# Turned inputs, degrees counted on TensorE, and permutations as single-record transposes in a graph-network kernel

## What was changed

adj, w1 and w2 reach the chip transposed, so the six transposes of the weights on TensorE and their copies on ScalarE go. One comparison for a group writes the nonzeros of the transposed adj as ones (`nzT`). A product of ones with `nzT` gives every row's degree on all partitions, and a product of `nzT` with a column of ones gives it down the partitions; both have the tie-breaking term added by a further product. The three permutation products and the turn of hsum are issued as transposes.

```diff
@@ PLACE @@
-    dve_deg=[-16, -13, 3, 27], pe_key=[-16, -14, 7, 31], dve_place=[-14, -13, 7, 31],
+    dve_nzT=[-16, -13, 3, 27], pe_key=[-16, -14, 7, 31], dve_place=[-14, -13, 7, 31],
...
-W1_AT, W2_AT = -15, -2
...
-        adj_v = adj.rearrange("b n j -> n b j")
+        adj_v = adj_turned.rearrange("b j n -> j b n")
...
-            sp.dma_start(w1_in[:, :, :], w1.rearrange("l o c -> o l c")).then_inc(w1_loaded, 16)
+            sp.dma_start(w1T[:, :, :], w1_turned).then_inc(w1_loaded, 16)
...
-            sp.dma_start(w2_in[:, :, :], w2.rearrange("l o c -> o l c")).then_inc(w_in, 16)
+            sp.dma_start(w2T[:, :, :], w2_turned).then_inc(w_in, 16)
...
@@ TensorE @@
-            def w1_step():
-
-                pe.wait_ge(ident_in, 16)
-                pe.wait_ge(w1_loaded, 16)
-                claim("PM", "w1")
-                for l in range(LAYERS):
-                    for half in range(2):
-                        i = 2 * l + half
-                        last = nc.tensor.transpose(PM[:, 128 * i:128 * i + 128], w1_in[:, l, D * half:D * half + D], ident)
-                last.then_inc(written["PM"], 1)
-
-            def w2_step():
...
             def key_step(c):
 
                 all_of, columns = span(c)
-                pe.wait_ge(diag_ok, all_of.stop)
+                pe.wait_ge(nzT_ok, c + 1)
                 claim("PA", ("key", c))
-                mm(PA[:, 0:columns], onesb, degdiag[:, all_of, :], start=True, stop=False)
+                mm(PA[:, 0:columns], onesb, nzT[:, all_of, :], start=True, stop=False)
                 ties = tiediag.rearrange("p (a i) -> p a i", a=1).broadcast_to((128, len(GROUPS[c]), 128))
-                mm(PA[:, 0:columns], onesb, ties, start=False, stop=True).then_inc(written["PA"], 1)
+                mm(PA[:, 0:columns], onesb, ties, start=False, stop=True)
+                for i, g in enumerate(GROUPS[c]):
+                    own = PA[:, columns + i:columns + i + 1]
+                    mm(own, nzT[:, g, :], onesb[:, 0:1], start=False, stop=False, skip_group_check=True)
+                    last = mm(own, tiediag, onesb[:, 0:1], start=False, stop=True, skip_group_check=True)
+                last.then_inc(written["PA"], 1)
...
-                    last = mm(PA[:, 128 * i:128 * i + 128], x_in[:, g, :], perm[:, g, :], start=True, stop=True)
+                    last = mm(PA[:, 128 * i:128 * i + 128], x_in[:, g, :], perm[:, g, :], start=True, stop=True, is_transpose=True)
...
-                    last = mm(PB[:, 128 * i:128 * i + 128], adj_in[:, g, :], perm[:, g, :], start=True, stop=True)
+                    last = mm(PB[:, 128 * i:128 * i + 128], adj_in[:, g, :], perm[:, g, :], start=True, stop=True, is_transpose=True)
...
-                    last = mm(PB[:, 128 * i:128 * i + 128], perm[:, g, :], adj1[:, g, :], start=True, stop=True)
+                    last = mm(PB[:, 128 * i:128 * i + 128], adj1[:, g, :], perm[:, g, :], start=True, stop=True, is_transpose=True)
...
-                    mm(PM[:, 0:128], hsum[:, g, :], ident, start=True, stop=False)
+                    mm(PM[:, 0:128], hsum[:, g, :], ident, start=True, stop=False, is_transpose=True)
...
@@ VectorE @@
-            def deg_step(c):
+            def nzT_step(c):
 
                 all_of, _ = span(c)
                 dve.wait_ge(adj_loaded[load_of[all_of.stop - 1]], 16)
-                for g in GROUPS[c]:
-                    last = V.tensor_scalar(junk[:, 0, g, :], adj_in[:, g, :], 0.0, None, ALU.not_equal, ALU.add,
-                                           accum_out=deg[:, g:g + 1])
-                last.then_inc(deg_ok, 1)
-                dve.wait_ge(deg_ok, c + 1)
-                if c == 0:
-                    dve.wait_ge(bits_in, 16)
-                for g in GROUPS[c]:
-                    V.tensor_scalar(degdiag[:, g, :], identb, deg[:, g:g + 1], None, ALU.mult).then_inc(diag_ok, 1)
+                V.tensor_scalar(nzT[:, all_of, :], adj_in[:, all_of, :], 0.0, None, ALU.not_equal).then_inc(nzT_ok, 1)
+
+            def place_step(c):
+
+                dve.wait_ge(written["PA"], number("PA", ("key", c)))
                 if c == 0:
                     dve.wait_ge(order_in, 16)
-                V.tensor_scalar(key[:, all_of], deg[:, all_of], tie, None, ALU.add).then_inc(key_ok, 1)
-
-            def place_step(c):
-
-                dve.wait_ge(written["PA"], number("PA", ("key", c)))
-                dve.wait_ge(key_ok, c + 1)
+                _, columns = span(c)
                 for i, g in enumerate(GROUPS[c]):
-                    last = V.tensor_scalar(junk[:, 1, g, :], PA[:, 128 * i:128 * i + 128], key[:, g:g + 1], None,
-                                           ALU.is_gt, ALU.add, accum_out=place[:, g:g + 1])
+                    last = V.tensor_scalar(junk[:, 1, g, :], PA[:, 128 * i:128 * i + 128], PA[:, columns + i:columns + i + 1],
+                                           None, ALU.is_gt, ALU.add, accum_out=place[:, g:g + 1])
                 last.then_inc(read["PA"], 1)
...
@@ kernel @@
+    w1 = _np.asarray(inputs['L0_gnn_w1']).reshape(LAYERS, D, 2, D).transpose(3, 0, 2, 1).reshape(D, LAYERS, 2 * D)
+    w2 = _np.asarray(inputs['L0_gnn_w2']).transpose(2, 0, 1)
+    turned = [('adj_turned', _np.asarray(inputs['adj']).swapaxes(1, 2)), ('w1_turned', w1), ('w2_turned', w2)]
```

More of the change, by code:

```diff
@@ L168, in constants, with gnn_kernel @@
             np.concatenate([bits(a) for a in b], 1))
-def gnn_kernel(nc, x, adj, w1, b1, w2, b2, cf, cb, out):
+def gnn_kernel(nc, x, adj, b1, b2, adj_turned, w1_turned, w2_turned, cf, cb, out):
     f32, bf16, u16 = mybir.dt.float32, mybir.dt.bfloat16, mybir.dt.uint16
@@ L195, in gnn_kernel @@
         pick, every = [CB[:, SMALL_B + i * SLOTS:SMALL_B + (i + 1) * SLOTS].rearrange("p (n e) -> p n e", e=128) for i in (2, 1)]
-        w1_in = sb("w1_in", [128, LAYERS, 2 * D])
-        w2_in = sb("w2_in", [128, LAYERS, D])
         w1T = sb("w1T", [128, LAYERS, 2 * D])
@@ L212, in gnn_kernel @@
         junk = sb("junk", [128, 3, GRAPHS, 128], bf16)
-        deg = sb("deg", [128, GRAPHS])
-        key = sb("key", [128, GRAPHS])
         place = sb("place", [128, GRAPHS])
-        degdiag = sb("degdiag", [128, GRAPHS, 128], bf16)
+        nzT = sb("nzT", [128, GRAPHS, 128], bf16)
         perm = sb("perm", [128, GRAPHS, 128])
@@ L272, in gnn_kernel @@
         uv_done, z_done, sum_done, count_done = [sem(f"pe_{s}") for s in "uv z sum count".split()]
-        wT_ok, uvhi_ok, uvmid_ok, root_ok, table_ok = [sem(f"act_{s}") for s in "wT uvhi uvmid root table".split()]
+        uvhi_ok, uvmid_ok, root_ok, table_ok = [sem(f"act_{s}") for s in "uvhi uvmid root table".split()]
         m_ok = [sem(f"act_m{q}") for q in range(QUADS)]
-        (deg_ok, key_ok, diag_ok, perm_ok, nz_ok, take_ok, uvrest_ok, ones_ok, warm_ok, last_mlo_ok, sT_ok,
+        (nzT_ok, perm_ok, nz_ok, take_ok, uvrest_ok, ones_ok, warm_ok, last_mlo_ok, sT_ok,
          norm_ok, quarter_ok, outs_ok, overs_ok, some_ok,
          flag_ok) = [sem(f"dve_{s}") for s in (
-            "deg key diag perm nz take uvrest ones warm last_mlo sT norm quarter outs overs some flag".split())]
+            "nzT perm nz take uvrest ones warm last_mlo sT norm quarter outs overs some flag".split())]
         mrest_ok = [sem(f"dve_mrest{q}") for q in range(SPLIT_QUADS)]
@@ L512, in uv_step @@
                 if k == 0:
-                    pe.wait_ge(read["PM"], number("PM", "w1"))
+                    pe.wait_ge(w1_loaded, 16)
                 if k:
@@ L586, in msg_step @@
                 pe.wait_ge(sT_ok, k + 1)
+                if k == 0:
+                    pe.wait_ge(w_in, 48)
                 if l == 0:
@@ L604, in prepare @@
                 for c in due("pe_index", n): index_step(c)
-                if n == W1_AT: w1_step()
-                if n == W2_AT: w2_step()
                 keep_warm(WARM_AT.get(n, 0))
@@ L727, in prepare @@
                 for c in due("act_rowsum", n): rowsum_copy(c)
[L728 to L731, removed]
                 for c in norms_due("act_root", n): root_step(c)
@@ L1014, in prepare @@
             def prepare(n):
-                for c in due("dve_deg", n): deg_step(c)
+                for c in due("dve_nzT", n): nzT_step(c)
                 for c in due("dve_place", n): place_step(c)
@@ L1109, in _ @@
                     general(b)
-_INS = ['x', 'adj', 'L0_gnn_w1', 'L0_gnn_b1', 'L0_gnn_w2', 'L0_gnn_b2']
+_INS = ['x', 'adj', 'L0_gnn_b1', 'L0_gnn_b2']
 def kernel(**inputs):
@@ L1123 @@
     args, per_core = [], [dict() for _ in range(CORES)]
-    for name, a in [(n, inputs[n]) for n in _INS] + [('tables_f32', cf), ('tables_bf16', cb)]:
+    w1 = _np.asarray(inputs['L0_gnn_w1']).reshape(LAYERS, D, 2, D).transpose(3, 0, 2, 1).reshape(D, LAYERS, 2 * D)
+    w2 = _np.asarray(inputs['L0_gnn_w2']).transpose(2, 0, 1)
+    turned = [('adj_turned', _np.asarray(inputs['adj']).swapaxes(1, 2)), ('w1_turned', w1), ('w2_turned', w2)]
```

(3 more changed lines are left out.)

## The computation

```python
h = x                                    # (64, 128 nodes, 128)
for l in range(2):
    ai = einsum('bnd,od->bno', h, w1[l][:, :128])
    aj = einsum('bnd,od->bno', h, w1[l][:, 128:])
    m = relu(ai[:, :, None, :] + aj[:, None, :, :] + b1[l])
    m = einsum('bijd,od->bijo', m, w2[l]) + b2[l]
    h = h + (m * adj[..., None]).sum(axis=2)
out = layernorm(x + h)                   # over the last axis, eps 1e-5
```

## Where the time went without the edit

| | before |
|---|---|
| time, median | 134.09 us |
| span of the profiled execution | 132.2 us |
| TensorE products (PE) | 109.9 us, 83% of the span |
| TensorE weight loads (PEld) | 102.9 us, 78% |
| VectorE (DVE) | 95.6 us, 72% |
| GpSimd (POOL) | 70.6 us, 53% |
| ScalarE (ACT) | 49.1 us, 37% |
| chain that ended last, VectorE / TensorE | 39% / 32% |
| VectorE busy from 12 to 30 us | 17.2 us of 18 |
| VectorE busy from 40 to 60 us | 19.6 us of 20 |
| TensorE busy from 24 to 30 us | 3.1 us of 6 |
| TensorE busy from 40 to 60 us | 18.3 us of 20 |
| TensorE busy from 60 to 120 us | 56.5 us of 60 |

### Profiler output for the unedited kernel

How to read it: one execution, slowest core, us unless ns; L and a number is a source line. 1 busy time by engine, 2 the same in 40 slices (tenths; PEclk the granted TensorE clock), 3 DMA queues, 4 the chain that set the end, 5 groups by cost and what they waited for, 6 DMA issues and landing times.

```text
span 132.2 us, 4059 instructions; the slowest of 8 cores (129.4 to 132.2 us)
## 1 busy us (share of the span) xinstructions
PE 109.9 (83%) x1593; PEld 102.9 (78%) x1593; DVE 95.6 (72%) x317; ACT 49.1 (37%) x116; POOL 70.6 (53%) x90
## 2 busy tenths in 40 slices
PE   6698889919989989968999978999699999986300
PEld 7586589918979989957999968999699999976200
DVE  1458999992999999994267997697448678659600
ACT  3024453513544425404344444325164454422000
POOL 0029725950546785945435856736763673682530
PEclk9999999995999999996799997569999999999555
DMA  4899150121201230121320213121302131210110
GB/s 70 187 226 268 55 170 0 33 54 33 54 0 30 57 74 15 35 52 32 79 58 5 54 41 73 30 57 31 91 5 50 38 79 41 52 40 5 45 42 5
DMA packets 20157, 7.82 MB, mean 59 GB/s; under 512 B 16546, under 2 KB 19494, under 8 KB 20134
## 3 DMA queue, kind: packets, MB, share of 16 engines
q1 hardware_dynamic: 19878, 6.99, 22.6%
q0 software_dynamic: 256, 0.52, 1.1%
HBM read 5.57 MB, written 1.90 MB: 56 GB/s over the span
## 4 chain that ended last, share of the span: by engine, by line
DVE 39%; PE 32%; issue 8%; POOL 6%; DMA 4%; SPq 2%; ACT 2%; another core or an unknown queue 2%; POOLq 1%; DVEq 0%
DVE take L915 15%; PE Z L571 11%; DVE mrest L944 6%; PE PS L549 4%; DMA adj_in<-in_adj_dram 4%; POOL out_dram L827 4%; PE Z L576 3%; PE PS L535 3%; POOL mlo L798 2%; DVE perm L885 2%; DVE uvrest L936 2%; DVE Wparts L927 2%; DVE sT L955 2%; PE PU L517 2%; DVE degdiag L870 2%
## 5 line engine op out<-in xcount | busy, mean ns | idle before, releaser
L571 PE MATMUL Z<-parts,take 128*128 128x128 bf16 x528 | 51.8, 225 | 1.0 <-DVE take L915 0.8
L798 POOL TENSOR_TENSOR mlo<-mrest 128x512 bf16<-128x512 f32 x31 | 32.6, 1052 | 35.3 <-DVE mrest L944 35.2
L571 PEld LDWEIGHTS Z<-parts,take 128*128 128x128 bf16 x528 | 40.9, 106 | 1.9 <-issue 1.5
L688 ACT ACTIVATE m<-Z 128x512 f32<-128x512 f32 (+1 forms) x48 | 26.8, 560 | 31.8 <-PE Z L576 29.7
L576 PE MATMUL Z<-ustack,CB 99*128 99x128 bf16 x154 | 35.2, 228 | 0.0
L944 DVE TENSOR_TENSOR mrest<-m 128x512 f32<-128x512 f32 x32 | 23.8, 745 | 5.3 <-ACT m L688 5.2
L915 DVE TENSOR_TENSOR take<-rank,CB 128x112 bf16<-128x112 bf16 (+9 forms) x88 | 24.7, 345 | 0.0
L535 PE MATMUL PS<-W,m 128*128 128x32 f32 (+1 forms) x96 | 17.5, 265 | 0.4 <-DVE W L929 0.4
L535 PEld LDWEIGHTS PS<-W,m 128*128 128x128 f32 x96 | 15.8, 203 | 1.3 <-DVE W L929 0.9
L549 PE MATMUL PS<-Wparts,mlo 128*128 128x96 bf16 (+3 forms) x128 | 16.4, 193 | 0.0
L549 PE MATMUL PS<-Wparts,mrest 128*128 128x96 bf16 (+3 forms) x128 | 16.0, 193 | 0.0
(11 more groups left out here) (96 smaller groups left out, 183.3 us busy)
## 6 DMA issues: line engine op xcount, KB each, us to landing
bounce<-parts SPq DMA_DIRECT2D x14, 96.0 KB, 2.1
ustack<-bounce SPq DMA_DIRECT2D x14, 96.0 KB, 2.1
CB<-in_tables_bf_dram SPq DMA_DIRECT2D x3, 352.0 KB, 6.4
ustack<-bounce SPq DMA_DIRECT2D x14, 72.0 KB, 2.4
CF<-in_tables_f_dram SPq DMA_DIRECT2D x1, 289.0 KB, 6.1
adj_in<-in_adj_dram SPq DMA_DIRECT2D x2, 128.0 KB, 3.7
x_in<-in_x_dram SPq DMA_DIRECT2D x2, 128.0 KB, 5.0
w_in<-in_L_gnn_w_dram SPq DMA_DIRECT2D x1, 256.0 KB, 5.1
```

Of the source, the lines that this page charges most:

```text
L571: mm(o, take[:, g, 128 * t:128 * t + 128], parts[:, s, p, D:2 * D], start=(p == 0), stop=False)
L688: nc.scalar.activation(m[:, k % 2, tiles, :], Z[q][:, 0:tiles.stop - tiles.start, :], ACT.Relu).then_inc(m_ok[q], 1)
L798: P.tensor_tensor(mlo[:, k % 2, tiles, :], rest, top(rest), ALU.subtract).then_inc(mlo_ok[q], 1)
```

## Measured

The edit cost 0.93% of the run time.

The changed kernel took 135.21 us (median of 12 executions, 133.81 to 136.70), the kernel before 134.49 us in executions on the same chips (median of 12). The ratio is 1.0093, with a 95% interval of 1.0048 to 1.0138: slower by 0.9%, where 2.3% faster was forecast. Ratios here compare undisturbed executions only, so they can differ a little from the ratio of the medians.

A forecast was written before the change was run, and what follows sets the result against it. The prediction took VectorE to bound the kernel in the preparation of the graphs, where the change acts. Its terms, 1.5 + 0.4 + 0.7 + 0.5 = 3.1 us saved, led to 131.0 us, range 129.2 to 133.6 us.

The forecast's parts named there:

- the missing transposes of the weights: Preparation: the weights' transposes that go lie in a stretch that waits for data, so their removal is worth nothing.
- The way to the other side: Added products delay place, the clock falls in one more stretch of fuller TensorE work: 135.6 us; slower by over 1%: 0.09.
- Third group's degree work: On the chain ending last: one 0.39 us comparison replaces 2.0 us of VectorE steps, removing 1.6 us; 1.5 us counted.
- Second group: Degdiag's 0.68 us leave the chain, four added small products stand between comparison and place; 0.4 us counted.
- Fourth group: Same 1.6 us saved on a nearly full VectorE, but TensorE is nearly full there too; 0.7 us counted.
- Transposes of the later groups: Twelve single-record transposes save about 0.14 us each, 1.7 us; eight added small products take back 0.6 us; 0.5 us counted.
- The sum of 3.1 us: Total forecast gain: 1.5 third group, 0.4 second, 0.7 fourth, 0.5 transposes of the later groups.

## Looking back

### Why the prediction was wrong

**The main cause.** The change made the kernel slower because TensorE's granted clock fell from 2.4 to 1.2 GHz in the preparation and at the start of the first turn. Between 10 and 24 us every core spent 6.8 to 11.6 us at half rate, mean 9.2 us; before, it was 0.0 us. With 34 idle products added in that stretch, and nothing else changed, the changed kernel went from 1.0093 to 0.9926 of the kernel before, while the same idle products in the kernel before did nothing (1.0031, 0.9964 to 1.0098). They took the median span of a core from 130.8 to 128.2 us. The end of the first turn, at which VectorE begins to add up its sums, shows the cost directly: it came at 33.1 to 34.7 us in the changed kernel, and with the idle products at 31.8 to 32.2 us on the seven cores that kept the full clock. Over 32 cores of the changed kernel and three variants of it, each us at half rate between 10 and 24 us goes with 0.24 us at the end of the first turn and with 0.44 us of span. The 9.2 us are so worth some 2.2 us by the end of the first turn and up to 4.0 us in all, an estimate; the part behind the first turn is a correlation and not shown to be the clock's.

**The step that failed.** The prediction put the missing transposes of the weights at nothing, as they "go in a stretch that waits for data", and it put the shorter permutations of the first two groups at nothing too, as it counted only the twelve transposes of the two later groups. This shorter work ahead of the first turn was worth a loss. On core 0, at full clock, a permutation step of the second group holds TensorE for 0.38 to 0.44 us instead of 0.61 to 0.68 us, and the weights' steps (0.60 and 0.44 us) are gone. In the profiled execution five of the eight cores had fallen to half rate at 8.0 to 9.7 us, during or soon after the first group's short steps; two of them came back at 12.4 and 12.5 us and fell again at 15.8 and 15.9 us, the other three came back at 19.5 to 21.6 us. Two more fell at 14.7 and 15.4 us. The kernels with and without each half of the change place the blame, by one profiled execution each: half rate of 0.0 us before, 2.8 us with all of the change but the transposes, 6.2 us with the transposes alone, 9.2 us with both. By that the transposes carry about two thirds. The mean clock of all compared executions gives them more: 0.936 to 0.939 before, 0.928 without them, 0.899 with them alone, 0.912 with both. Alone on the kernel before they cost 1.8% (0.3 to 3.2%); with the products put back the change gains 0.9% (0.3 to 1.4%).

The Trainium skill, "TensorE: Matmul & The Clock Gate", Part 4 (PE-mode transpose), states that the full clock does not engage for transposes, as they do not count as activity of the engine in the same way. By that rule the clock would fall with the transposes, and it did. But with each transpose issued twice, still as transposes, half rate shrank from 9.2 to 2.3 us and the ratio was 0.9928. So here the time that they hold TensorE matters too, and the measurement goes against reading the rule as "a transpose counts for nothing". The Trainium skill, "TensorE: Matmul & The Clock Gate", Part 1 (The HAM clock gate), has the half rate as the default state that activity releases. The trace agrees: all eight cores of the kernel before had reached the full clock by 10.2 us and kept it to at least 29 us, and the slowest fell at 30.0 us, behind a stretch in which TensorE had been busy for 3.1 us of 6.

**The way to the other side** was named with its time, 135.6 us, and the measured 135.21 us lies by it. That is luck, as its reason was upside down: it had the clock fall from fuller TensorE work, and the clock fell from emptier work. It also had the added products delay the step that finds each row's place, which for the second group began 0.6 us earlier.

**Point by point.**
- Third group's degree work, 1.5 us forecast: the sizes were off. The comparison was priced at 0.39 us by a like-shaped one and took 0.93 us on the chain, so the degree work fell from 2.0 us by 1.1 us. It took 0.29 us where no instruction of GpSimd was under way as it began. Started at 24.21 us, shortly after GpSimd's mlo (24.04 us, 1.04 us long), it ended 0.15 us after that had ended, and the one at 52.39 us did the same beside an mlo from 52.34 us. The Trainium skill, "SBUF — State Buffer", section "SBUF: two separate sides", has VectorE and GpSimd share a port pair that one of them holds for its whole instruction; on VectorE's side that concerns its two-port modes, which tensor_scalar (the kind of this comparison) can enter. These rows agree with it. In the kernel before, the two degdiag of this group (VectorE's step that spreads the degrees) waited likewise: the first ended 0.05 us after an mlo, the second 0.05 us after GpSimd's next instruction, and together they took 1.02 us, where the first group's two took 0.25 us each with GpSimd idle. The price of a like-shaped row holds only with the same neighbour on GpSimd.
- Second group, 0.4 us forecast: on the slowest core the place step began at 9.98 instead of 10.57 us, a gain of 0.6 us, and gave it back at once, since the layer product behind it took 1.17 us at half rate instead of 0.65 us. The first take began at 14.39 instead of 14.09 us. The four added small products took 0.09 us of the chain there (9.86 to 9.95 us), where 0.07 us each would make 0.28 us.
- Fourth group, 0.7 us forecast: too much. Its degree work lies in the fifth turn, which took 7.1 instead of 7.3 us on seven of the eight cores, a gain of 0.2 us.
- Transposes of the later groups, 0.14 us each, of which half counted after the added products were taken off: the size was right (0.12 to 0.14 us), and those of the fourth group counted in full, not by half. The fourth group's transposes lie in the sixth turn, which took 7.1 us before, 6.9 us with the three permutations as products in the changed kernel, and 6.2 us with them as transposes, wherever the clock was full.
- The sum of 3.1 us is about right for a core at full clock. With idle products in both kernels the median core gained 2.4 us on its kernel before in one (130.6 to 128.2 us) and lost 0.4 us in the other (129.6 to 130.0 us), a difference of 2.8 us. That is made of parts that missed both ways: 0.2 us where 0.7 us was forecast in the fifth turn, 0.9 us in the sixth, and 1.2 us by the end of the first turn (33.2 us in the mean before, 32.0 us on the seven cores at full clock); the degree work of the second and third groups, forecast at 0.4 and 1.5 us, lies ahead of that. The metric takes the slowest of eight cores, though, and one core that falls sets it: with seven cores at 126.1 to 128.2 us, the eighth took 133.1 us. So with the same idle products at the start of both, the change gains 1.0% (0.1 to 2.0%, an estimate from the two intervals) and not 2.3%.

**What stays open.** The half rate at the start does not account for the whole loss in the profiled execution. In the mean of the eight cores the first turn ended 0.7 us later than before (33.9 against 33.2 us), and from there to the end both kernels took 97.4 us; with the idle products it took 95.3 us. So some 2 us that the change saves in the turns were lost again there. Three cores took 7.7 us for the sixth turn, as their clock had fallen again at 60.5 to 63.6 us, and three others took 7.8 to 9.0 us for the seventh, where the kernel before took 5.0 to 6.1 us. On the slowest core the seventh turn has a wait of 2.17 us that ended at 68.46 us: the transfer of its stacked parts was issued at 65.35 us and landed at 68.37 us, so the trace has this wait as one for that transfer. The kernels with the products put back or the idle products added took 5.0 to 6.7 us for the seventh turn, with doubled transposes one core took 7.0 us, and with the transposes alone on the kernel before, which had 6.2 us of half rate at the start, it took 5.0 to 6.1 us. So the half rate at the start does not bring the long seventh turn by itself, and what brings it is not shown.

### What to carry to other kernels

Before work is taken from TensorE, look at what keeps its clock up there. In a stretch where it waits for others, work that costs nothing to do can be what lets the next, bound stretch run at the full clock; here 34 products on zeros were worth 1.7% in the changed kernel, and nothing in the kernel before, whose clock was full there. Read the clock of every core and the spacing of the products, not the page of one core: the page of the slowest core showed a full clock to 20 us, through a stretch in which the products ran at half rate. And where the metric is the slowest core, a saving counts only if it holds on all of them.

### What the runs showed of the hardware that was not expected

- The same program in one execution fell to half rate on one core and not on seven (133.1 us against 126.1 to 128.2 us). Whether a core falls is not settled by the program alone.
- A comparison of 128x256 float32 on VectorE took 0.29 us when GpSimd was idle at its start and 1.02 to 1.14 us when an instruction of GpSimd (1.04 us long) was under way, ending 0.15 us after it.
- A transpose issued twice held TensorE as long as a float32 product (0.61 to 0.66 us for two pairs) and the clock stayed up about as well (2.3 against 2.8 us at half rate in the mean of the cores).
